# Waiting for finished stores on GpSimd instead of TensorE, and loading SyncE's step numbers with limits, in a graph network kernel

## The chip, the cores and the metric

The kernel runs on one core of a Trainium2 chip. Times are device microseconds (us) of one execution; the time of a kernel is the median of its runs. One execution was taken with the hardware profiler; its span reaches from the first to the last instruction.

## The reference

Four graph layers run over 3125 nodes with 256 features and 100,000 edges, sorted by destination: a weighted sum over neighbours, two attention convolutions with batch normalisation, an attention layer of four heads, and a normalised convolution. The stage that is changed prepares the first and the last layer:

```python
h = jnp.maximum(_layernorm(x, axis=-1), 0.0)
x = x + _L0_gnn_ref(h, edge_weight, src, dst)    # segment_sum(edge_weight[:, None] * h[src], dst)
...
coef = dinv[src_sl] * dinv[dst_sl]               # last layer
agg = segment_sum(x[dst_sl] * coef[:, None], src_sl)
```

Both are done as products with dense matrices over (destination, source) pairs: one holds how many edges a pair has, one the sum of their weights.

## The kernel before

The function `build_matrices` builds these matrices in 1440 **steps**. A step takes a window of 128 edges and one group of five destination nodes (640 groups, `NSUB`; a group has as many steps as windows touch it). For each step

- ScalarE makes, for four steps at a time, a 0/1 tile of a part of the source index (lines L641 and L648, semaphore `placed`);
- GpSimd, in `weigh`, copies the edge attributes beside it (L630) and multiplies the tile by the edge weights (L631, semaphores `carried` and `weighed`). These tiles lie in a ring of four, `rhs`;
- VectorE compares an edge's row key with the row numbers (L700; ScalarE does it for one step in eight);
- TensorE multiplies the two tiles (L689) into one of four PSUM banks, after a wait for the addition four steps earlier (`done`);
- VectorE adds the product to what the previous step left (L705) in place `u` of a ring of 32 places, `kept`.

When the last step of a group is added, SyncE stores the place of that step to HBM in two pieces (`store`, L612: 112 and 13 partitions), counted by the semaphores `stored[q]`, four in turn. SyncE's program is written out, not looped. For each block of 16 stores it first loads 16 numbers of steps and then 16 numbers of places into registers (`stores_of`, L600); each store waits for its step (L610). Eighteen small loads of later tables are strewn in.

VectorE's program is also written out. TensorE, GpSimd and ScalarE go through loops of 45 turns of 32 steps (`pipelined`, eight calls of a stage for four steps each; its L105 is the loop). Every 16 steps someone must make sure that the ring's places which are written next have been stored: a table `room_needed` has for these pauses four counts, one for each `stored[q]`. It asks for the stores of all groups before that of 16 steps ago. In the kernel before TensorE loads the eight counts of a turn (`room_of`, L668) and waits in `multiply` (L679).

The stage runs from about 95 to 1030 us. It ends in a barrier of all engines after the last store has landed. The next stage reads the matrices back (L800). These lines say how a wait stands in the program of an engine:

```python
sp.wait_ge(done, steps)                    # store: a register's value
pe.wait_ge(stored[q], of[q])               # multiply: at two of the eight calls of a turn
after(act, product, t4, 4, 4)              # place: the ring of four tiles
```

A load of register values with `min_val` and `max_val` writes behind the load a check of each value at run time: a condition from register operations and an instruction that asserts it. With `skip_runtime_bounds_check_because` the limits are only noted, and nothing is written.

Of the kernel before, what the change touches and what calls it, by code (L numbers as in the profile page):

```python
# [55 lines left out]
NSUB = NP // SUB  # L56
SROWS = SUB * NB
SU, KU, PAUSE = 32, 16, 16
# [3 lines left out]
HELD = SU  # L62
# [6 lines left out]
def flat(ap):  # L69
    return ap.rearrange("p a c -> p (a c)")  # L70
# [504 lines left out]
def build_matrices(nc, m, a, name):  # L575

    with stage_of(nc, name) as (st, block):
        keyed, key_gap, keyed_act = st.sem("keyed"), st.sem("key_gap"), st.sem("keyed_act")
        measured, placed, carried, weighed, product, done = (
            st.sem(k) for k in ("measured", "placed", "carried", "weighed", "product", "done"))  # L580
        stored, cleared, numbered = st.sems("stored", 4), st.sem("cleared"), st.sem("numbered")
        rows_read = st.sem("rows_read")
        rows = [(t[:, :], a[k].partition_broadcast(P)) for k, t in m.bc.items()]
        rows += [(t[:, r, :], a[k][r].partition_broadcast(P)) for k, t in m.We_bc.items() for r in (0, 1)]
        numbers = m.ps[7][:, 0:P]
        t = m.steps
        rhs, pick, gap, kept = t["rhs"], t["pick"], t["gap"], t["kept"]

        def col(table, g):
            return table[:, bass.ds(g, 1)]  # L590

        @block.sync
        def _(sp):
            for q in range(4):
                sp.sem_inc(stored[q], 32)

            def stores_of(first, n, turn):
                got = []
                for r, (least, most) in enumerate(((1, STEPS), (0, HELD - 1))):
                    _, values = nc.values_load_multi_w_load_instructions(  # L600
                        t["stores"][r][:, bass.ds(first, n)], engines=[mybir.EngineType.SP], min_val=least, max_val=most,
                        skip_runtime_bounds_check_because="a step is at most the last one, a place of the ring below its length")
                    got.append(values)
                return list(zip(*got))

            def store(k, u, turn, of):
                steps, place = of
                q = u % 4
                sp.wait_ge(stored[q], 32 * nth(u, turn, 4, KU))
                sp.wait_ge(done, steps)  # L610
                for lo, hi in ((0, SPLIT), (SPLIT, SROWS)):
                    sp.dma_start(t["pairs"][k * SROWS + lo:k * SROWS + hi, :], kept[lo:hi, bass.ds(place, 1), :].rearrange(  # L612
                        "p s c -> p (s c)")).then_inc(stored[q], 16)
                if k % 8 == 7 and k // 8 < len(rows):
                    sp.dma_start(*rows[k // 8]).then_inc(rows_read, 16)

            straight([(0, store)], stores_of, NSUB, KU)
            for q in range(4):
                sp.wait_ge(stored[q], 32 * (NSUB // 4 + 1))
            sp.wait_ge(rows_read, 16 * len(rows))  # L620

        @block.gpsimd
        def _(pool):
            nc.gpsimd.memset(kept[:, :, EXTRA + 3:AW], 0.0).then_inc(cleared, 1)
            nc.gpsimd.memset(kept[:, HELD - 1, 0:EXTRA + 3], 0.0).then_inc(cleared, 1)  # L625

            def weigh(t4, u, turn, of):
                q = u % 4
                pool.wait_ge(placed, t4 + 1)
                nc.gpsimd.tensor_copy(rhs[q][:, :, EXTRA:EXTRA + 3], t["attr"][:, bass.ds(t4 * 4, 4), :]).then_inc(carried, 1)  # L630
                nc.gpsimd.tensor_tensor(rhs[q][:, :, P:2 * P], rhs[q][:, :, 0:P], last(t["weight"][:, bass.ds(t4 * 4, 4)], P),  # L631
                                        ALU.mult).then_inc(weighed, 1)

            pipelined(pool, [(0, weigh)], None, STEPS // 4, SU // 4)

        @block.scalar
        def _(act):
            def distance(t4, u, turn, of):
                after(act, placed, t4, 2)
                for j in range(4):  # L640
                    ins = nc.scalar.activation(gap[u % 2][:, j, :], m.irow[:, :], ACT.Abs, bias=col(t["low"], t4 * 4 + j))  # L641
                ins.then_inc(measured, 1)

            def place(t4, u, turn, of):
                q = u % 4
                act.wait_ge(measured, t4 + 1)
                after(act, product, t4, 4, 4)
                nc.scalar.activation(rhs[q][:, :, 0:P], gap[u % 2], ACT.Relu, scale=-1.0, bias=m.one[:, 0:1]).then_inc(placed, 1)  # L648

            def key_distance(t4, u, turn, of):  # L650
                if u % 2:
                    after(act, product, t4, 2, 4)
                    nc.scalar.activation(pick[7], m.irow[:, :], ACT.Abs, scale=-1.0,
                                         bias=col(t["key"], t4 * 4 + 3)).then_inc(key_gap, 1)

            def pick_row(t4, u, turn, of):
                if u % 2:
                    act.wait_ge(key_gap, turn * (SU // 8) + u // 2 + 1)
                    nc.scalar.activation(pick[7], pick[7], ACT.Relu, scale=-1.0, bias=m.one[:, 0:1]).then_inc(keyed_act, 1)

            pipelined(act, [(2, key_distance), (0, distance), (2, pick_row), (1, place)], None, STEPS // 4, SU // 4)

        @block.tensor
        def _(pe):
            def room_of(first, n, turn):
                got = [None] * n
                if not isinstance(turn, int):
                    _, values = nc.values_load_multi_w_load_instructions(  # L668
                        flat(t["room_needed"][:, bass.ds(turn * (SU // PAUSE), SU // PAUSE), :]),
                        engines=[mybir.EngineType.PE], min_val=32, max_val=32 * (NSUB // 4 + 1),  # L670
                        skip_runtime_bounds_check_because="32 for each store and 32 more, so it is positive")
                    for k in range(SU // PAUSE):
                        got[k * PAUSE // 4] = values[4 * k:4 * k + 4]
                return got

            def multiply(t4, u, turn, of):
                if of is not None:
                    for q in range(4):
                        pe.wait_ge(stored[q], of[q])  # L679
                pe.wait_ge(carried, t4 + 1)  # L680
                pe.wait_ge(weighed, t4 + 1)
                for j in range(4):
                    if u % 2 and j == 3:
                        pe.wait_ge(keyed_act, turn * (SU // 8) + u // 2 + 1)
                    else:
                        pe.wait_ge(keyed, turn * (SU // 8 * 7) + u // 2 * 7 + u % 2 * 4 + j + 1)
                    if not isinstance(t4, int) or t4:
                        pe.wait_ge(done, t4 * 4 + (j - 3))
                    nc.tensor.matmul(m.ps[j][:, 0:EXTRA + 3], pick[(u * 4 + j) % 8], rhs[u % 4][:, j, :],  # L689
                                     start=True, stop=True).then_inc(product, 1)  # L690

            pipelined(pe, [(0, multiply)], room_of, STEPS // 4, SU // 4)

        @block.vector
        def _(dve):
            def pick_rows(g, u, turn, of):
                if g % 8 == 7:
                    return
                after(dve, product, g, 8)
                nc.vector.tensor_scalar(pick[u % 8], numbers, t["key"][:, g:g + 1], None, ALU.is_equal).then_inc(keyed, 1)  # L700

            def add(g, u, turn, of):
                dve.wait_ge(product, g + 1)
                after(dve, done, g, 1)
                nc.vector.scalar_tensor_tensor(kept[:, u, 0:EXTRA + 3], kept[:, (u - 1) % HELD, 0:EXTRA + 3],  # L705
                                               t["same"][:, g:g + 1], m.ps[u % 4][:, 0:EXTRA + 3], ALU.mult,
                                               ALU.add).then_inc(done, 1)

            nc.vector.tensor_copy(numbers, m.irow[:, :]).then_inc(numbered, 1)
            dve.wait_ge(numbered, 1)  # L710
            dve.wait_ge(cleared, 2)
            straight([(0, pick_rows), (4, add)], None, STEPS, SU)
# [1302 lines left out]
```

## Time and profile before

| | us |
|---|---|
| three runs | 6479.65, 6481.76, 6489.5 |
| their median | 6481.76 |
| span of the profiled execution (first to last instruction) | 6476.5 |

The profiled execution has no time of its own beside its span; the span is 5.3 us below the median of the runs. In the profile PE is TensorE's multiplication and PEld its loading of weights, DVE is VectorE, ACT ScalarE, POOL GpSimd and SP SyncE. Instructions of an engine's sequencer (register operations, waits on semaphores, loads of registers, issues of transfers) do not count as busy time; in the views they carry a q, as SPq and PEldq. The names of tiles are those of the memory that a tile shares: `kept` appears as xr, `rhs` as zs, ohT and off, `pick` as locrow, `room_needed` as gath, the two lists of stores as prob and acc.

### The profile page before, as it was taken

The numbers are of one execution on the slowest core, as the hardware profiler recorded it, in microseconds if no ns is written. First come the engines' busy times: TensorE is split into PE (matmuls) and PEld (weight loads), VectorE is DVE, ScalarE is ACT, GpSimd is POOL, SyncE is SP. The second block draws the span as 40 slices with busy tenths as digits, with TensorE's granted clock in tenths as the row PEclk, the third lists the DMA queues.
The fourth block names the chain that finished last, engine by engine and source line by source line (L and its number), as shares of the span: only waits on it lengthen the run. The fifth ranks groups of instructions, "written<-read, shape, count | busy, mean of one in ns | idle before, by whom it ended". The sixth has DMA issues, their size and how long they took to land. (4 is left out here: it accounts for less than half of the span.)

```text
span 6476.5 us, 112764 instructions
## 1 busy us (share of the span) xinstructions
PE 4962.1 (77%) x28202; PEld 3616.4 (56%) x28559; DVE 4612.1 (71%) x17132; ACT 3308.1 (51%) x8567; POOL 3157.0 (49%) x3441
## 2 busy tenths in 40 slices
PE   4999999957777877784777777778377666667799
PEld 2444446835555655562656555556255555555588
DVE  8999993446777777775777677777477777777721
ACT  5888882025555555542555555555255555555520
POOL 2444446625555555532555555563255555555400
PEclk9999999979999999997999999999699999999999
DMA  2233347834444444422444444442233333333264
GB/s 57 62 90 103 114 119 262 308 96 99 105 103 106 105 106 106 107 64 64 104 102 105 104 102 105 105 107 66 65 98 100 101 101 102 101 100 101 74 161 115
DMA packets 606518, 695.46 MB, mean 107 GB/s; under 512 B 243043, under 2 KB 512656, under 8 KB 599802
## 3 DMA queue, kind: packets, MB, share of 16 engines
q0 software_dynamic: 128832, 362.75, 22.4%
q1 hardware_dynamic: 477370, 329.75, 18.5%
q14 instruction: 270, 2.21, 0.1%
q8 instruction: 46, 0.75, 0.0%
HBM read 589.91 MB, written 102.19 MB: 107 GB/s over the span
## 5 line engine op out<-in xcount | busy, mean ns | idle before, releaser
L982 POOL DMA_INDIRECT gath<-table,src_col x880 | 845.4, 961 | 892.0 <-issue 623.6
L982 POOL DMA_INDIRECT h<-table,src_col x880 | 840.7, 955 | 584.4 <-issue 584.4
L1121 PE MATMUL psum<-xr 128*128 x3520 | 1040.5, 398 | 36.1 <-ACT xr L1083 18.8
L1070 ACT CAST rows<-psum 128x128 bf16<-128x128 f32 x440 | 116.7, 265 | 1200.9 <-remote 762.6
L705 DVE SCALAR_TENSOR_TENSOR xr<-xr,gath,psum 128x259 f32<-128x259 f32 x1440 | 685.8, 476 | 27.1 <-PE psum L689 5.7
L1206 POOL DMA_INDIRECT gath<-table,src_col x440 | 423.3, 962 | 498.6 <-issue 335.1
L1121 PEld LDWEIGHTS psum<-xr 128*128 128x128 f32 x3520 | 550.5, 197 | 203.0 <-issue 54.3
L1007 DVE TENSOR_REDUCE seen<-psum 128x1 f32<-128x512 f32 x440 | 303.6, 690 | 496.2 <-PE psum L1132 357.4
L1001 DVE SCALAR_TENSOR_TENSOR zs<-zs,mean 128x256 f32<-128x256 f32 x1760 | 649.6, 423 | 0.0
L1206 POOL DMA_INDIRECT h<-table,src_col x440 | 421.9, 959 | 298.8 <-issue 298.8
L1122 PE MATMUL psum<-We,eaT 128*128 128x256 bf16 x1760 | 489.4, 278 | 0.0
L1141 PE MATMUL psum<-gath,prob 128*128 128x257 f32 x1760 | 432.9, 390 | 61.1 <-DVE acc L1053 52.5
L641 ACT ACTIVATE xr<-irow,gath 128x128 f32<-128x128 f32 x1440 | 457.3, 388 | 32.3 <-ACT zs L648 6.9
L1141 PE MATMUL psum<-h,prob 128*128 128x257 f32 x1760 | 430.0, 388 | 56.7 <-DVE acc L1053 37.0
L689 PE MATMUL psum<-zs,locrow 128*128 128x259 f32 x1440 | 414.4, 415 | 67.0 <-POOL zs L631 22.1
L1132 PE MATMUL psum<-rows,tilesel 128*128 128x128 bf16 x1760 | 175.0, 223 | 352.0 <-ACT rows L1070 298.1
L737 PE MATMUL psum<-h,xr 128*128 128x256 f32 x1900 | 420.1, 381 | 22.9 <-ACT h L281 13.1
L700 DVE TENSOR_SCALAR locrow<-psum,acc 128x128 f32<-128x128 f32 x1260 | 434.0, 345 | 0.3 <-POOL xr L625 0.3
L994 DVE TENSOR_TENSOR zs<-psum,gath 128x1024 f32<-128x1024 f32 x220 | 269.4, 1224 | 231.3 <-remote 156.2
L1141 PEld LDWEIGHTS psum<-gath,prob 128*128 128x128 f32 x1760 | 324.2, 194 | 141.9 <-issue 87.1
L1141 PEld LDWEIGHTS psum<-h,prob 128*128 128x128 f32 x1760 | 322.0, 193 | 133.2 <-issue 74.6
L737 PEld LDWEIGHTS psum<-h,xr 128*128 128x128 f32 x1900 | 363.7, 191 | 52.8 <-issue 1.1
(330 smaller groups left out, 11867.1 us busy)
## 6 DMA issues: line engine op xcount, KB each, us to landing
locrow<-g_locb SPq DMA_DIRECT2D x660, 128.0 KB
pairs<-xr SPq DMA_DIRECT2D x640, 115.5 KB
xr<-pairs SPq DMA_DIRECT2D x13, 1716.0 KB
gath<-table,src_col POOLq DMA_INDIRECT x1320
h<-table,src_col POOLq DMA_INDIRECT x1320
xr<-pairs SPq DMA_DIRECT2D x25, 832.0 KB
acc<-pairs SPq DMA_DIRECT2D x12, 1716.0 KB
xr<-pairs SPq DMA_DIRECT2D x13, 1584.0 KB
```

The costliest lines, as they stand in the source:

```text
L641: ins = nc.scalar.activation(gap[u % 2][:, j, :], m.irow[:, :], ACT.Abs, bias=col(t["low"], t4 * 4 + j))
L689: nc.tensor.matmul(m.ps[j][:, 0:EXTRA + 3], pick[(u * 4 + j) % 8], rhs[u % 4][:, j, :], start=True, stop=True).then_inc(product, 1)
L700: nc.vector.tensor_scalar(pick[u % 8], numbers, t["key"][:, g:g + 1], None, ALU.is_equal).then_inc(keyed, 1)
L705: nc.vector.scalar_tensor_tensor(kept[:, u, 0:EXTRA + 3], kept[:, (u - 1) % HELD, 0:EXTRA + 3], t["same"][:, g:g + 1], m.ps[u % 4][:, 0:EX ...
L737: mm = nc.tensor.matmul(sums_of(m, half, hb), lhs(i, hb), m.h[:, db, :], start=False, stop=(db == NB - 1 and (hb % 2 == 1 or hb == n - 1)))
L982: pool.indirect_dma_start(m.gath[r][:, j, :], None, table, bass.IndirectOffsetOnAxis(m.src_col[r][:, j:j + 1], 0)).then_inc(gathered[r], 16)
L1001: ins = nc.vector.scalar_tensor_tensor(m.zs[q][:, j, :], m.zs[q][:, j, :], 0.0, m.att_relu[:, :], ALU.max, ALU.mult, accum_out=m.dots[:, j ...
L1007: nc.vector.tensor_reduce(m.seen[:, 0:1], shown_ps[:, :], AX.X, ALU.max).then_inc(seen, 1)
L1121: nc.tensor.matmul(zb[q][:, j, :], m.hot[r][:, j, :], blk(m.xr, b, 0, D), start=True, stop=False)
L1122: mm = nc.tensor.matmul(zb[q][:, j, :], m.eaT[r][:, e], m.We12[c][:, :], start=False, stop=True)
L1141: mm = nc.tensor.matmul(sum_ps[:, 0:WA], m.prob[:, 0, j * P:(j + 1) * P], m.gath[u % RG][:, j, 0:WA], start=(j == 0), stop=(j == T - 1))
L1206: pool.indirect_dma_start(m.gath[r][:, j, :], None, table, bass.IndirectOffsetOnAxis(m.src_col[r][:, j:j + 1], 0)).then_inc(gathered[r], 16)
```

## The change

GpSimd loads the counts of `room_needed` and waits for the stores, at the head of `weigh`; TensorE does neither any more. The counts are loaded without a reason to skip their check. SyncE's two loads of a block are written as two calls instead of a loop; that of the step numbers no longer has a reason to skip the check, that of the places keeps one.

```diff
             def stores_of(first, n, turn):
-                got = []
-                for r, (least, most) in enumerate(((1, STEPS), (0, HELD - 1))):
-                    _, values = nc.values_load_multi_w_load_instructions(
-                        t["stores"][r][:, bass.ds(first, n)], engines=[mybir.EngineType.SP], min_val=least, max_val=most,
-                        skip_runtime_bounds_check_because="a step is at most the last one, a place of the ring below its length")
-                    got.append(values)
-                return list(zip(*got))
+                _, steps = nc.values_load_multi_w_load_instructions(
+                    t["stores"][0][:, bass.ds(first, n)], engines=[mybir.EngineType.SP], min_val=1, max_val=STEPS)
+                _, places = nc.values_load_multi_w_load_instructions(
+                    t["stores"][1][:, bass.ds(first, n)], engines=[mybir.EngineType.SP], min_val=0, max_val=HELD - 1,
+                    skip_runtime_bounds_check_because="a place of the ring is below its length")
+                return list(zip(steps, places))
...
         @block.gpsimd
...
+            def room_of(first, n, turn):
+                got = [None] * n
+                if not isinstance(turn, int):
+                    _, values = nc.values_load_multi_w_load_instructions(
+                        flat(t["room_needed"][:, bass.ds(turn * (SU // PAUSE), SU // PAUSE), :]),
+                        engines=[mybir.EngineType.Pool], min_val=32, max_val=32 * (NSUB // 4 + 1))
+                    for k in range(SU // PAUSE):
+                        got[k * PAUSE // 4] = values[4 * k:4 * k + 4]
+                return got
+
             def weigh(t4, u, turn, of):
                 q = u % 4
+                if of is not None:
+                    for k in range(4):
+                        pool.wait_ge(stored[k], of[k])
                 pool.wait_ge(placed, t4 + 1)
...
-            pipelined(pool, [(0, weigh)], None, STEPS // 4, SU // 4)
+            pipelined(pool, [(0, weigh)], room_of, STEPS // 4, SU // 4)
...
         @block.tensor
-            def room_of(first, n, turn):
...
             def multiply(t4, u, turn, of):
-                if of is not None:
-                    for q in range(4):
-                        pe.wait_ge(stored[q], of[q])
                 pe.wait_ge(carried, t4 + 1)
...
-            pipelined(pe, [(0, multiply)], room_of, STEPS // 4, SU // 4)
+            pipelined(pe, [(0, multiply)], None, STEPS // 4, SU // 4)
```

## Rows read from the trace of the kernel before

**Rows 1.** Busy time of each engine (instructions), clock, DMA share, GB/s, in one stretch.
```profile
700.00:850.00 150.00, 140.49 (x464) 71.82 (x464) 146.43 (x435) 126.45 (x349) 68.76 (x116) 1.00 0.39 115
```

**Rows 2.** Line L705: durations min/median/max, first and last start; idle before it, until.
```profile
L705 DVE SCALAR_TENSOR_TENSOR xr<-xr,gath,psum x1440: 470/475/486, 95.4 to 1029.7; 128x259 f32<-128x259 f32 x180
...
  PE psum L689: 5.7, 6
  issue: 2.2, 11
```

**Rows 3.** SyncE's waits (us, times, longest): 335:455, 455:575, 575:695, 695:815, 815:935, 935:1031.
```profile
SPq L610 <- DVE xr L705: 35.5, 54, 1.3
SPq L610 <- DVE xr L705: 24.2, 52, 1.1
SPq L610 <- DVE xr L705: 13.6, 37, 0.8
SPq L610 <- DVE xr L705: 5.5, 15, 0.6
SPq L610 <- DVE xr L705: 0.9, 3, 0.4
SPq L619 <- DMA pairs<-xr: 1.2, 1, 1.2
```

**Rows 4.** Line L612: store issues in the same stretches (durations ns, first and last start).
```profile
L612 SPq DMA_DIRECT2D pairs<-xr x153: 310/311/724, 334.9 to 453.9; - x153
L612 SPq DMA_DIRECT2D pairs<-xr x176: 310/311/527, 455.4 to 574.8; - x176
L612 SPq DMA_DIRECT2D pairs<-xr x195: 310/311/678, 574.8 to 694.5; - x195
L612 SPq DMA_DIRECT2D pairs<-xr x210: 310/310/687, 695.0 to 814.9; - x105
L612 SPq DMA_DIRECT2D pairs<-xr x214: 310/310/487, 814.9 to 934.9; - x107
L612 SPq DMA_DIRECT2D pairs<-xr x172: 310/310/539, 934.9 to 1028.6; - x172
```

**Rows 5.** Lines L600, L610 and L612, the whole stage: SyncE's instructions.
```profile
L600 SPq TENSOR_LOAD <-prob x40: 1140/1221/1369, 89.9 to 1011.1; - x40
L600 SPq TENSOR_LOAD <-acc x40: 972/977/987, 91.1 to 1012.3; - x40
L610 SPq EVENT_SEMAPHORE  x640: 17/17/17, 116.8 to 1028.0; - x160
L612 SPq FUSED_REGOPS  x1280: 46/46/55, 116.9 to 1028.5; - x183
L612 SPq DMA_DIRECT2D pairs<-xr x1280: 304/311/1124, 117.0 to 1028.6; - x183
```

**Rows 6.** Timeline (start, us) of SyncE's last block of 16 stores.
```profile
1013.51 15.41 SPq L612 DMA_DIRECT2D pairs<-xr  x32
```

**Rows 7.** Lines L668 and L680: TensorE's load of counts and its register operations.
```profile
L668 PEldq TENSOR_LOAD <-gath x44: 587/644/839, 114.6 to 1006.4; - x44
L680 PEldq ALU_OP  x308: 32/32/32, 116.9 to 1025.5; - x154
```

**Rows 8.** Timeline around one turn of TensorE's loop, idle time before in brackets.
```profile
506.94 0.20 POOL L630 COPY zs<-acc 128x12 f32 x1 [1.98 <-ACT zs L648]
507.09 1.04 POOL L631 TENSOR_TENSOR zs<-zs,gath 128x512 f32<-128x512 f32 x1
...
510.50 1.80 PE L689 MATMUL psum<-zs,locrow 128*128 128x259 f32 x7 [1.22 <-DVE xr L705]
...
511.25 0.48 DVE L705 SCALAR_TENSOR_TENSOR xr<-xr,gath,psum 128x259 f32<-128x259 f32 x1
```

**Rows 9.** Timeline at the last pause of the stage.
```profile
1018.71 5.45 PE L689 MATMUL psum<-zs,locrow 128*128 128x259 f32 x16 [1.58 <-DMA pairs<-xr]
...
1019.60 0.48 DVE L705 SCALAR_TENSOR_TENSOR xr<-xr,gath,psum 128x259 f32<-128x259 f32 x1 [0.42 <-PE psum L689]
```

More of the change, by code:

```diff
@@ L664, in _ @@
         def _(pe):
-            def room_of(first, n, turn):
[L666 to L674, printed above, removed]
             def multiply(t4, u, turn, of):
-                if of is not None:
-                    for q in range(4):
-                        pe.wait_ge(stored[q], of[q])
                 pe.wait_ge(carried, t4 + 1)
```

## The prediction

> **What bounds the kernel now.** The change touches one stage, the building of the dense pair matrices, so I read that stage alone, first through the busy time of the engines in one stretch of it. VectorE works 146.43 of 150 us, TensorE 140.49, GpSimd 68.76 [rows 1]. A busy share does not yet say what sets the pace, so the next view is that of the line of the additions: over the whole stage VectorE stood idle before them for 5.7 us because of TensorE and 2.2 us for no reason that shows [rows 2]. Two conclusions. VectorE sets the pace, one step each 0.65 us. And whoever relieves TensorE can win at most 5.7 + 2.2 = 7.9 us, 0.12% of 6476.5 us, less than the 0.2% (13 us) that a measurement of this kernel can tell from no change.
>
> One engine never counts as busy: SyncE, which issues the stores and does all of its work in its sequencer. For it I read its waits by stretch [rows 3] beside its issues in the same stretches [rows 4]. A wait of line L610 on the addition is free time of SyncE: it is ahead and has nothing to store. That time shrinks from 35.5 us (335 to 455 us) over 24.2, 13.6 and 5.5 to 0.9 us (815 to 935 us); from 935 us on no such row is left, SyncE only works off what has piled up. The reason stands in the counts: 153 store issues in the first of these stretches, 214 in the fifth (two issues for each store). At the end both queues run out together: the last addition starts at 1029.7 us and takes 0.47 [rows 2]; the last store is issued at 1028.6 us and takes 0.31 [rows 4, 5], and SyncE waits 1.2 us more for its landing [rows 3], so until 1030.1. The stage ends by whichever is later. SyncE is thus a second bound that today just ties with VectorE.
>
> **The change part by part.**
>
> *TensorE loses its loads and waits.* 44 loads of 0.644 us [rows 7] and eight semaphore waits a turn go away. At a turn TensorE stood still for 1.22 us; the additions of VectorE went on without an idle entry at 511.25 [rows 8]. This pause was covered: value between 0 and 7.9 us; I take 0, since the engine behind it did not stop.
>
> *GpSimd gets them.* Per turn one load, between TensorE's 0.644 us and the dearest kind on SyncE, 1.22 us [rows 5, 7]; eight checks (price below, 0.17 each, at most 0.33), 1.4 to 2.6 us; eight waits whose values have long been reached, some 0.4 us. Together 2.4 to 4.2 us. The cover: GpSimd sits idle 1.98 us before its copy at 506.94, is done at 507.09 + 1.04 = 508.13, and TensorE multiplies with that tile at 510.50, 2.37 us later [rows 8]. 1.98 + 2.37 = 4.35 us hold even the dear end, without the reserve behind TensorE. I take 0. Were this cover gone, every us of lateness would count 44 times.
>
> *The wait moves forward in the chain.* Behind a waiting GpSimd stand its copy and multiplication (0.20 + 1.04 us, rows overlapping to 1.19), then TensorE, then VectorE; before, only the last two. So a store that is really late costs up to 1.2 us more each time. Before, one such wait can be seen with its damage: 1.58 us of TensorE at 1018.71 and 0.42 of VectorE [rows 9]. Late stores come only where SyncE is behind, and there the time that the stores take is counted below; I take 0, the bound for the last wait is 1.2 us.
>
> *SyncE's step numbers are loaded with limits.* The two loads of a block of 16 stores stay (1.22 and 0.98 us [rows 5]), in the same order. But the step numbers no longer name a reason to skip the check, so that behind the load each of the 16 values is compared with 1 and 1440 and an assertion is issued: 640 checks on SyncE, 352 on GpSimd. The trace shows none, for both loads of today skip them; the price must come from neighbours. A store is five instructions: wait 0.017, twice a register operation of 0.046 and a DMA issue of 0.311 us [rows 5], 0.731 together. In a block without waits 32 issues span 15.41 us [rows 6], 0.963 a store; so (0.963 - 0.731) / 5 = 0.046 us pass between two instructions. An instruction thus costs 0.063 (like the wait) to 0.092 us (like the register operation). For a check: below, one instruction like the cheapest, 0.063; above, three comparisons that are not fused, each like TensorE's ALU operation of 0.032 us [rows 7] plus 0.046, and an assertion of 0.092: 0.33. Nothing about it can be a gain. I take a fused register operation, 0.092, and an assertion halfway between the two kinds, 0.077: **0.17 us a store**, since register operations on SyncE's line appear only in fused form.
>
> The sum, stretch by stretch: stores (half the issues of rows 4) x 0.17, minus the free time (rows 3), never below zero.
> 335 to 455: 76.5 x 0.17 = 13.0 < 35.5, so 0. 455 to 575: 88 x 0.17 = 15.0 < 24.2, so 0. 575 to 695: 16.6 - 13.6 = 3.0. 695 to 815: 17.9 - 5.5 = 12.4. 815 to 935: 18.2 - 0.9 = 17.3. From 935: 14.6. Sum 47.3 us, or +0.73%.
> This does not stay in SyncE: the ring holds 32 steps, so VectorE can run only so far ahead until a wait for stores holds it; and the stage's barrier waits for the last store anyway. The profiled execution would go from 6476.5 to 6523.8 us. The median of the three runs, 6481.76, lies 5.3 us above that span; with the same offset I predict 6481.76 + 47.3 = **6529 us**.
>
> **The rivals.**
>
> *The check is nearly free, no measurable change.* Place: SyncE behind its load. With 0.063 the same sum gives 1.1 + 5.8 + 5.4 = 12.3 us, 6494 us; below about 0.065 us a store it stays under 13 us. For it: the shortest row on SyncE is 0.017 us. Against it: 0.046 us lie between any two instructions, and a condition with two limits plus an assertion is at least two. 10%.
> The Trainium skill, page "Runtime: NRT & Kernel Launch", section "Instruction fetch mechanics", names an issue floor of about 20 cycles an instruction; at SyncE's 1.2 GHz (page "Trainium Kernel Development and Optimization", section "NeuronCore Architecture") that is, as an estimate, 17 ns, and two instructions would cost 0.033 us a store and 5 us in all. The trace agrees with the 17 ns as the duration of the shortest instruction, not as the price of one; by that rule alone I give this rival 3 of its 10%.
>
> *A light check.* Two of the cheapest instructions, 0.126: 7.7 + 12.6 + 10.8 = 31 us, 6513 us; a single one that costs 0.092 lies between this and the first rival. 12%.
>
> *A dear check.* Nothing fused, 0.33: 4.8 + 18.6 + 29.2 + 34.4 + 28.4 = 115 us, 6597 us. For it: three operations for one condition. It would also use up the cover on GpSimd. 14%.
>
> *GpSimd becomes late.* If its turn takes 6 us instead of at most 4.2, 1.65 us stick out 44 times; where SyncE is behind anyway this is swallowed, over the first 480 us (23 turns of 20.9 us, 32 steps of 0.65) it adds 38 us to the 47: 6567 us. Against it: the 4.35 us of cover. 4%.
>
> *Faster.* It would take free checks and all of VectorE's idle time won back, and even then 7.9 us are less than 13. 2%.
>
> **How the numbers follow.** Forecast 58% (0.14 to 0.24 a store: 35 to 75 us by the same sum, 6517 to 6557), nearly free 10%, light 12%, dear 14%, GpSimd late 4%, faster 2%. The range goes from the cheapest single instruction, 6494, to the dear bound, 6600 (115 us and the 1.2 of the last wait). Slower: 58 + 12 + 14 + 4 = 88%; same 10%; faster 2%.
>
> **What would show it.** Right: on SyncE 640 new instructions or pairs at the load of the step numbers, some 2.7 us of them behind each of 40 load pairs; SyncE's waits on additions fall from the sums of rows 3 towards nothing already at 575 us; idle entries of VectorE appear in the second half of the stage, at pauses 16 steps apart, with GpSimd waiting for stores ahead of them; the stage ends near 1077 instead of 1030 us, while every later stage keeps its length. Wrong: if SyncE still has waits after 815 us, the check is cheaper than taken; if idle entries of VectorE come each 20.9 us from the start of the stage, it is GpSimd's turn; if the first 500 us get shorter, TensorE's pauses mattered.

## The result, and the profile after

| | before | after |
|---|---|---|
| median of 4 runs each (before: the three above and one more), us | 6483.43 | 6564.24 |
| lowest and highest, us | 6479.65 to 6489.5 | 6561.06 to 6569.16 |
| span of the profiled execution, us | 6476.5 | 6567.4 |

The ratio is 1.0125, with a 95% interval of 1.0111 to 1.014: the kernel became slower by 80.8 us. The prediction had said slower, 6529 us, with a range of 6494 to 6600.

The view of the stretches comes first (engines as in [rows 1]: PE, PEld, DVE, ACT, POOL, then the granted clock, DMA share and GB/s). Up to 550 us the pace has not changed, VectorE works 146 of 150 us as in [rows 1]; from 700 us on it works only 125 and 120, and TensorE's multiplication, ScalarE and GpSimd work less as well.

```profile
250.00:400.00 150.00, 146.64 (x464) 69.40 (x464) 146.59 (x436) 126.55 (x349) 68.65 (x116) 1.00 0.28 80
400.00:550.00 150.00, 146.18 (x463) 69.34 (x462) 146.38 (x434) 126.37 (x348) 68.13 (x116) 1.00 0.32 94
...
700.00:850.00 150.00, 124.12 (x389) 73.31 (x388) 125.37 (x366) 104.92 (x291) 55.76 (x96) 0.89 0.33 97
850.00:1000.00 150.00, 118.16 (x371) 69.32 (x371) 120.32 (x352) 102.93 (x284) 55.66 (x96) 0.89 0.33 97
```

No counted engine fills its stretch any more. The engine that does is again the one that never counts as busy. SyncE's waits for an addition (in all, times, longest) in the stretches of [rows 3] are, after the change, these for 335 to 455 and 455 to 575 us; from 575 us on there is no such row, only the last wait for landings:

```profile
SPq L609 <- DVE xr L703: 15.2, 23, 1.2
SPq L609 <- DVE xr L703: 1.7, 5, 0.4
...
SPq L618 <- DMA pairs<-xr: 1.2, 1, 1.2
```

What SyncE does instead stands in its lines (durations in ns min/median/max, first and last start). The first three groups are its load of step numbers with the new instructions, the load of places, and a store; then come GpSimd's load of counts, and the additions with VectorE's idle time before them:

```profile
L598 SPq FUSED_REGOPS  x640: 147/147/187, 90.6 to 1097.1; - x160
L598 SPq SEQ_ASSERT  x640: 18/18/37, 90.8 to 1097.3; - x160
L598 SPq TENSOR_LOAD <-prob x40: 1157/1222/1299, 89.3 to 1092.0; - x40
...
L600 SPq TENSOR_LOAD <-acc x40: 974/977/994, 95.1 to 1097.3; - x40
...
L609 SPq EVENT_SEMAPHORE  x640: 17/17/17, 116.1 to 1112.9; - x160
...
L611 SPq FUSED_REGOPS  x1280: 46/46/56, 116.1 to 1113.4; - x183
L611 SPq DMA_DIRECT2D pairs<-xr x1280: 304/311/1955, 116.2 to 1113.5; - x183
...
L629 POOLq FUSED_REGOPS  x352: 147/147/179, 109.2 to 1079.0; - x176
L629 POOLq SEQ_ASSERT  x352: 18/18/28, 109.4 to 1079.1; - x176
L629 POOLq TENSOR_LOAD <-gath x44: 562/567/837, 108.4 to 1076.7; - x44
...
L703 DVE SCALAR_TENSOR_TENSOR xr<-xr,gath,psum x1440: 469/475/486, 94.8 to 1116.6; 128x259 f32<-128x259 f32 x180
...
  PE psum L687: 81.6, 44
  issue: 2.0, 10
```

A check is the two instructions that the prediction had assumed, one fused register operation and one assertion for each of 640 values. The assertion is as short as a wait (18 ns), but the fused operation takes 147 ns, three times the 46 ns of those that a store needs. With the time between instructions the trace has 0.190 us from the start of the fused operation to that of the assertion and 0.062 to the next check: 0.252 us a check. The rows say about the same: the last load of steps and the last load of places start 5.3 us apart, before 1.2 us [rows 5], and 4.1 / 16 is 0.26. Loads and stores kept their durations. SyncE's pace in stretches where it waits for nothing gives the same price. These are its loads of step numbers, one for each 16 stores, before from 935 to 1020 us and after from 695 to 1000 us (first and last start):

```profile
L600 SPq TENSOR_LOAD <-prob x5: 1214/1226/1228, 940.5 to 1011.1; - x5
L598 SPq TENSOR_LOAD <-prob x14: 1214/1226/1237, 698.7 to 982.6; - x14
```

A block of 16 stores takes (1011.1 - 940.5) / 4 = 17.65 us before and (982.6 - 698.7) / 13 = 21.84 after, 0.26 us a store more.

VectorE's idle time because of TensorE rose from 5.7 us [rows 2] to 81.6, and the last addition ends at 1117.1 instead of 1030.2 us. What follows the stage took 5450.3 us, before 5446.3.

How SyncE's lateness reaches VectorE is seen in the timeline (start, duration, engine, line; idle time before it and what ended it in brackets), in a pause late in the stage and, ahead of it, at a turn of the loop where SyncE had little time to spare left; the row behind them is GpSimd's wait instructions at that turn, the longer of the two 1971 ns:

```profile
466.35 0.19 POOL L642 COPY zs<-acc 128x12 f32 x1 [4.17 <-ACT zs L660]
466.49 1.04 POOL L643 TENSOR_TENSOR zs<-zs,gath 128x512 f32<-128x512 f32 x1
466.81 0.48 DVE L703 SCALAR_TENSOR_TENSOR xr<-xr,gath,psum 128x259 f32<-128x259 f32 x1
467.86 3.44 PE L687 MATMUL psum<-zs,locrow 128*128 128x259 f32 x14 [1.06 <-POOL zs L642]
468.11 0.47 DVE L703 SCALAR_TENSOR_TENSOR xr<-xr,gath,psum 128x259 f32<-128x259 f32 x1
...
841.47 0.20 POOL L642 COPY zs<-acc 128x12 f32 x1 [6.49 <-DMA pairs<-xr]
842.99 5.45 PE L687 MATMUL psum<-zs,locrow 128*128 128x259 f32 x16 [3.83 <-POOL zs L642]
843.73 0.48 DVE L703 SCALAR_TENSOR_TENSOR xr<-xr,gath,psum 128x259 f32<-128x259 f32 x1 [2.52 <-PE psum L687]
851.26 0.20 POOL L642 COPY zs<-acc 128x12 f32 x1 [5.23 <-DMA pairs<-xr]
```

```profile
L640 POOLq EVENT_SEMAPHORE  x2: 17/994/1971, 464.0 to 464.1; - x2
```

At 841.47 GpSimd had waited for a store, so TensorE stood 3.83 us and VectorE 2.52 us. At 466.35 GpSimd stood 4.17 us to load, check and wait, 1.97 us of them in the wait instruction for stores, and TensorE stood 1.06; the additions of VectorE show no idle entry.

### The profile page after: what moved, and what is told of

Read it like the earlier page. It is cut to its first block and busy times, and to the rows that moved or that the text cites. A ratio compares the mean times of both kernels' runs of the same rounds, so it can differ in the third digit from the quotient of the medians.

```text
span 6567.4 us, 114749 instructions
## 1 busy us (share of the span) xinstructions
PE 4998.6 (76%) x28202; PEld 3649.4 (56%) x28559; DVE 4624.2 (70%) x17132; ACT 3301.7 (50%) x8567; POOL 3149.4 (48%) x3442
## 3 DMA queue, kind: packets, MB, share of 16 engines
q0 software_dynamic: 128832, 362.75, 22.2%
## 5 line engine op out<-in xcount | busy, mean ns | idle before, releaser
L703 DVE SCALAR_TENSOR_TENSOR xr<-xr,gath,psum 128x259 f32<-128x259 f32 x1440 | 685.9, 476 | 107.5 <-PE psum L687 81.6
L687 PE MATMUL psum<-zs,locrow 128*128 128x259 f32 x1440 | 470.5, 454 | 115.9 <-POOL zs L642 94.8
L687 PEld LDWEIGHTS psum<-zs,locrow 128*128 128x128 f32 x1440 | 262.8, 212 | 320.7 <-issue 157.1
```

## The experiments

Two theories stood against each other. The first: SyncE is a second bound, and each 0.1 us more for a store shows, less the free time that SyncE still had. The rival: the wait on GpSimd, with its load and checks, is what delays the chain. Between them stands a third: SyncE's stores are late, and the wait's place on GpSimd makes each late store cost more. In each run the times are compared with runs of the kernel before on the same chip, in the same session (medians of before there: 6478.34 us for e1 to e4, 6477.36 for e5 and e6, 6461.19 for e7 to e9).

**SyncE's step numbers without a check (e1).** The check is skipped as before, and of each number the lower 16 bits are loaded (the upper ones are zero); GpSimd stays as in the kernel after.

```diff
-                    t["stores"][0][:, bass.ds(first, n)], engines=[mybir.EngineType.SP], min_val=1, max_val=STEPS)
+                    halves(t["stores"][0])[:, bass.ds(first, n), 0], engines=[mybir.EngineType.SP], min_val=1, max_val=STEPS,
+                    skip_runtime_bounds_check_because="a step is at most the last one")
```

> SyncE reads the lower 16 bits of each step number, so that no check is written; GpSimd keeps its load, its checks and its waits. If SyncE's checks are the whole loss: back to the time before, 6483 us within 13 us, the last addition near 1030 us, SyncE's free time before 1030 us back near 230 us. If the wait on GpSimd is the loss or a part of it: it stays near 6564 us, or between the two, with idle time of VectorE at pauses 16 steps apart.

Measured: 6519.52 us, ratio 1.0062 (1.004 to 1.0084). Half of the loss stayed, and the load's own row says why:

```profile
L603 SPq TENSOR_LOAD <-prob x40: 3424/3507/3682, 89.5 to 1048.8; - x40
```

The load of 16 strided halves takes 3.507 us instead of 1.222, which is 0.143 us a store. The run thus did not take the cost away, it made it smaller, and the sum of the prediction with 0.143 gives 0.3 + 9.5 + 14.4 + 12.3 = 36.6 us; the medians differ by 41. SyncE's waits in the stretches from 335 and from 455 us were

```profile
SPq L615 <- DVE xr L709: 24.9, 39, 1.3
...
SPq L615 <- DVE xr L709: 10.3, 27, 1.0
```

where [rows 3] less 76.5 and 88 stores of 0.143 leave 24.6 and 11.6. This speaks for SyncE; it does not yet clear GpSimd.

**No checks at all (e2).** As the run above, and GpSimd's counts are read in the same way (`halves3` is the same view of a table with one dimension more).

```diff
-                        flat(t["room_needed"][:, bass.ds(turn * (SU // PAUSE), SU // PAUSE), :]),
-                        engines=[mybir.EngineType.Pool], min_val=32, max_val=32 * (NSUB // 4 + 1))
+                        flat(halves3(t["room_needed"])[:, bass.ds(turn * (SU // PAUSE), SU // PAUSE), :, 0]),
+                        engines=[mybir.EngineType.Pool], min_val=32, max_val=32 * (NSUB // 4 + 1),
+                        skip_runtime_bounds_check_because="32 for each store and 32 more, so it is positive")
```

> As e1, and GpSimd's counts are read as 16 bits too, so that it has no check either; its load and its waits stay. If SyncE's checks are the whole loss: the same as e1, 6483 us within 13 us. If the checks of GpSimd's turn cost something (0.227 us each, 352 of them, 80 us if none were covered): below e1 by what is not covered.

Measured: 6524.72 us, ratio 1.0061 (1.0038 to 1.0084), the same as the run above: nothing was won. It is a weak test, since the eight checks were traded for a dearer load, 2.067 us instead of 0.567:

```profile
L640 POOLq TENSOR_LOAD <-gath x44: 1812/2067/2648, 109.2 to 1036.6; - x44
```

**The waits back on TensorE, SyncE's checks kept (e3).** `room_of` and the four waits stand in TensorE's program again, as before, only with the 16-bit load.

```diff
             def weigh(t4, u, turn, of):
                 q = u % 4
-                if of is not None:
-                    for k in range(4):
-                        pool.wait_ge(stored[k], of[k])
...
             def multiply(t4, u, turn, of):
+                if of is not None:
+                    for q in range(4):
+                        pe.wait_ge(stored[q], of[q])
```

> SyncE's checks stay as in the changed kernel; the load of counts (16 bits, no check) and the waits for stores go back to TensorE. If SyncE's checks are the whole loss: 6564 us within 13 us, nothing is won back. If the wait's place on GpSimd is the loss: 6483 us. If late stores cost up to 1.2 us more each because GpSimd's work stands behind the wait: 54 times 1.2, up to 65 us below 6564.

Measured: 6614.14 us, ratio 1.0218 (1.0185 to 1.0252), slower than the whole change. The edit carried a cost of its own:

```profile
L672 PEldq TENSOR_LOAD <-gath x44: 1917/2068/2695, 114.0 to 1123.0; - x44
```

TensorE's load takes 1.42 us more than in [rows 7], and already the first 160 additions take 113.2 us instead of 104.4, some 1.8 us for each of five turns. So its time does not isolate SyncE's checks. What it does show: behind TensorE there is no room for another 1.4 us a turn, while behind GpSimd a whole load with eight checks fits. The 0.4 us by which a turn lost more than the load grew stays unexplained.

Its later stretches say more. From 695 us on SyncE has no wait for an addition here either, and from 695 to 1000 us its loads of step numbers come as far apart as in the kernel after:

```profile
L603 SPq TENSOR_LOAD <-prob x14: 1216/1222/1235, 697.4 to 981.4; - x14
```

That is (981.4 - 697.4) / 13 = 21.85 us a block, after the change 21.84. Where SyncE sets the pace, it made no difference whether TensorE or GpSimd waits for the stores; that speaks against the third theory. This stage ends 41 us later than in the kernel after, and the first 640 additions account for nearly all of it: 455 us against 415.

**Places checked too (e4).** Twice the suspected cost.

```diff
-                    t["stores"][1][:, bass.ds(first, n)], engines=[mybir.EngineType.SP], min_val=0, max_val=HELD - 1,
-                    skip_runtime_bounds_check_because="a place of the ring is below its length")
+                    t["stores"][1][:, bass.ds(first, n)], engines=[mybir.EngineType.SP], min_val=0, max_val=HELD - 1)
```

> The place numbers are checked as well: 1280 checks on SyncE in place of 640, 32 in each block, at 0.252 us each (as the profile of the changed kernel shows: 0.147 and 0.018 us and the time between). If SyncE's time bounds the stage: 0.504 us a store less the free time gives 3 us from 335 to 455 us, 20 to 575, 36 to 695, 47 to 815, 53 to 935 and 43 after, together 202 us, so 6685 us. If the loss comes from GpSimd: 6564 us, as now.

Measured: 6714.54 us, ratio 1.0366 (1.0333 to 1.0399): 236 us slower than before. The second check costs what the first does:

```profile
L598 SPq FUSED_REGOPS  x640: 147/147/187, 90.4 to 1241.9; - x160
L598 SPq SEQ_ASSERT  x640: 18/18/37, 90.6 to 1242.1; - x160
...
L600 SPq FUSED_REGOPS  x640: 147/147/152, 96.0 to 1246.9; - x160
L600 SPq SEQ_ASSERT  x640: 18/18/18, 96.2 to 1247.1; - x160
```

Nothing but SyncE's load changed against the kernel after, and the loss nearly trebled: no theory of GpSimd's load and checks alone explains that. The 34 us over the expected value show where the sum is too simple. From 335 to 455 us, where 76.5 stores of 0.504 should just have used up all free time of [rows 3], SyncE still had

```profile
SPq L608 <- DVE xr L702: 11.0, 17, 1.3
```

and yet a group of 160 additions there already took up to 119 us. The sum adds costs over a stretch of 120 us; 32 checks come in one lump of 8 us with two loads of 2.2, while a pause asks for stores of 16 steps ago, which leaves 16 x 0.65 = 10.4 us. That reading is argued from these rows, no run took the lump apart. From 575 us on, where SyncE has no waits, the price fits: from 695 to 1010 us

```profile
L598 SPq TENSOR_LOAD <-prob x12: 1133/1224/1236, 717.7 to 1003.6; - x12
```

gives 26.0 us a block, 4.15 more than the 21.84 of the kernel after, again 0.26 a store.

**One transfer for a store (e5).** To relieve SyncE with its checks kept: 125 partitions in one piece, the semaphores' counts halved.

```diff
-                for lo, hi in ((0, SPLIT), (SPLIT, SROWS)):
+                for lo, hi in ((0, SROWS),):
```

> All checks and the wait on GpSimd stay as in the changed kernel, but each store is one DMA of 125 partitions in place of two of 112 and 13 (the semaphore counts are halved to fit). SyncE saves a register operation and an issue a store, 0.046 + 0.311 and twice 0.046 us between them, 0.45 us, more than the 0.252 of the check. If the loss is SyncE's time, whatever it is spent on: back to 6480 us within 13 us, SyncE's waits on additions reach into the last 100 us of the stage. If the loss comes from the place of the wait on GpSimd or from GpSimd's own checks: it stays above 6500 us. If a DMA of 125 partitions lands much later than one of 112: idle time of VectorE at the pauses although SyncE has free time.

Measured: 6662.69 us, ratio 1.0289 (1.0272 to 1.0306). A miss: the relief brought another bound. SyncE's waits over the whole stage:

```profile
SPq L611 <- DMA pairs<-xr: 357.0, 407, 1.6
SPq L609 <- DVE xr L703: 191.0, 95, 20.0
```

In the kernel after, the first of these rows does not exist. Now SyncE waits 407 times for the landing of the store four before, since four in turn may be under way. SyncE stood idle for about half of the stage, so its time is no longer the only limit, and the run says nothing on what its checks cost in the kernel after.

**A clamp in place of the check (e6).** The step numbers are loaded unchecked from 0 on, and the register expression that a wait uses is bounded from below by 1. GpSimd keeps its load, checks and waits of the kernel after.

```diff
-                    t["stores"][0][:, bass.ds(first, n)], engines=[mybir.EngineType.SP], min_val=1, max_val=STEPS)
+                    t["stores"][0][:, bass.ds(first, n)], engines=[mybir.EngineType.SP], min_val=0, max_val=STEPS,
+                    skip_runtime_bounds_check_because="a step is at most the last one")
+                steps = [smax(x, 1) for x in steps]
```

> SyncE's step numbers are loaded without a check, and each store waits for the larger of the number and 1: one register operation a store, 0.08 to 0.09 us, in place of a check of 0.252. If SyncE's time bounds the stage: 0.085 us a store less the free time gives 3 + 8 + 7, about 18 us above before, some 6497 us. If the wait on GpSimd costs something of its own, that comes on top: over 6510 us.

Measured: 6479.35 us, ratio 1.0004 (0.9991 to 1.0016): the loss is gone, with everything on GpSimd in place. Even the expected rest of 18 us isn't there; in the profile the stage ends 4.9 us later than before, which the interval can't tell from nothing. The clamp is one instruction a store,

```profile
L612 SPq ALU_OP  x640: 33/33/55, 91.9 to 1030.8; - x160
```

but it took the place of the wait's own instruction of 17 ns, and the wait now rides on the next register operation; so by the durations a store costs 0.016 us more, not the 0.085 of a further instruction. SyncE's waits, in the stretches of [rows 3] from 335 to 935 us, are nearly those of before, 0.7 to 3.7 us less in each:

```profile
SPq L614 <- DVE xr L706: 34.0, 54, 1.3
SPq L614 <- DVE xr L706: 20.5, 50, 1.0
SPq L614 <- DVE xr L706: 10.2, 31, 0.7
SPq L614 <- DVE xr L706: 3.0, 10, 0.4
SPq L614 <- DVE xr L706: 0.2, 1, 0.2
```

This is the run that decides: the rival that GpSimd's load, checks and waits are themselves the loss falls.

**GpSimd's load and checks twice, and four times (e7, e8),** on the kernel with the clamp, to measure how much GpSimd could have carried.

```diff
-                    _, values = nc.values_load_multi_w_load_instructions(
+                    for _ in range(2):
+                        _, values = nc.values_load_multi_w_load_instructions(
```

> As e6, but GpSimd loads and checks the eight counts of a turn twice: one round is a load of 0.57 us and eight checks of 0.227 us with the time between them, 2.4 us, so that a turn needs 4.8 us and some 0.4 us of waits. If the cover is 4.35 us, as the prediction had it: 0.85 us stick out 44 times, 37 us, some 6516 us. If TensorE's lead over VectorE is a reserve behind it: 6480 us, no change. If the round already sticks out in e6: 2.4 us more 44 times, 106 us, 6585 us.

> As e7 with four rounds, 9.6 us and 0.4 us of waits a turn. With a cover of 4.35 us: 5.65 us stick out 44 times, 249 us, some 6728 us. With a reserve of about 1.4 us behind it: 187 us, 6666 us. If GpSimd's turn is hidden whatever its length: 6480 us.

Measured: 6530.57 us, ratio 1.0106 (1.0067 to 1.0146), and 6770.11 us, ratio 1.0464 (1.0424 to 1.0504). In the profiles the stage ends at 1079.5 and 1328.1 us, with the clamp alone at 1035.1. From two to four rounds that is (1328.1 - 1079.5) / 2 / 44 = 2.83 us a round and turn; what it has beyond the 2.4 us that a round's instructions take was not separated. The second round added (1079.5 - 1035.1) / 44 = 1.01 by the profiles, which come from two chips, and 1.58 by the medians on one chip (6530.57 - 6461.19 = 69.4, over 44). So 0.8 us (2.4 - 1.58) to 1.8 us (2.83 - 1.01) of it still found cover behind the first round of 2.4 to 2.8: the cover is some 3.2 to 4.6 us, and the 4.35 that the prediction had read from [rows 8] lies within. At such a turn, with one round (e6), two and four, the timeline has

```profile
506.38 0.20 POOL L645 COPY zs<-acc 128x12 f32 x1 [2.23 <-DMA pairs<-xr]
```

```profile
504.10 0.20 POOL L646 COPY zs<-acc 128x12 f32 x1 [4.73 <-DMA pairs<-xr]
...
506.35 0.48 DVE L707 SCALAR_TENSOR_TENSOR xr<-xr,gath,psum 128x259 f32<-128x259 f32 x1 [0.63 <-PE psum L691]
```

```profile
502.19 0.20 POOL L646 COPY zs<-acc 128x12 f32 x1 [9.52 <-ACT off L664]
```

an idle time of GpSimd of 2.23, 4.73 and 9.52 us, about 2.4 to 2.5 more for each round, and with two rounds VectorE begins to stand.

**The waits back on TensorE, with clamps on both engines (e9),** so that neither has checks.

```diff
+                        engines=[mybir.EngineType.PE], min_val=0, max_val=32 * (NSUB // 4 + 1),
+                        skip_runtime_bounds_check_because="32 for each store and 32 more, so it is positive")
+                    values = [smax(x, 1) for x in values]
```

> SyncE as in e6; the load of counts and the waits go back to TensorE, which waits for the larger of each count and 1 (eight register operations a turn of 0.032 us and about 0.06 between, 0.74 us). In e3 a load that took 1.42 us longer on TensorE slowed each turn by about 1.9 us, so TensorE has no reserve there: 0.74 to 1.2 us 44 times, 33 to 53 us above e6, 6512 to 6532 us. If TensorE's pause is covered, as the prediction had it: 6480 us.

Measured: 6484.55 us, ratio 1.002 (0.9998 to 1.0041); the interval holds no change. In the profile the stage ends at 1039.1 us, 4 us later than with the waits on GpSimd (e6, on another chip). Less than expected: eight operations a turn,

```profile
L682 PEldq ALU_OP  x352: 32/33/42, 115.3 to 1026.3; - x176
```

cost about 0.1 us a turn, so TensorE's turn has some room, though not the 1.4 us of e3. How much lies between stays open.

## Why the prediction was right, and where its size was off

**TensorE's relief is worth nothing: right.** The additions from the 1st to the 640th took 416 us before and 415 after (160 at a time: 104.4, 103.9, 103.8, 103.8 and 104.2, 103.8, 103.8, 103.5). Nothing was won where SyncE had time to spare.

**GpSimd's turn is covered: right.** The price was 2.4 to 4.2 us, and the trace gives about 2.4 for load and checks (0.6 to the first check, from there 0.178 + 0.049 = 0.227 for each of eight); a round more cost 2.83 in the stage. The cover was taken as 4.35; the runs with more rounds put it between some 3.2 and 4.6. The clamp run shows the whole of it at no cost that the interval can tell.

**The wait moved forward: right as a channel, and no cost of its own.** With the clamp the ratio is 1.0004; its last 160 additions took 110.3 us (before 104.2), where the last stores of the stage are late, and more than these 6 us the place of the wait can't have cost there. Where the checks bind, e3 has the same pace with the waits on TensorE. In the kernel after, the lateness does pass through GpSimd to TensorE and VectorE, at pauses 16 steps apart (841.47 and 851.26), as foretold.

**SyncE's check: the mechanism right, the term mis-sized.** The prediction took "a fused register operation, 0.092, and an assertion halfway between the two kinds, 0.077", together 0.17 us a store. The assertion came out at 0.062, the fused operation at 0.190: it was priced like those of a store, 46 ns, but one that compares a value with two limits takes 147. This one term is the miss. The same sum, stretch by stretch, with 0.252 for 0.17:

| stretch, us | stores x 0.252 | free time before | left free by the sum | measured | loss |
|---|---|---|---|---|---|
| 335 to 455 | 19.3 | 35.5 | 16.2 | 15.2 | 0 |
| 455 to 575 | 22.2 | 24.2 | 2.0 | 1.7 | 0 |
| 575 to 695 | 24.6 | 13.6 | 0 | 0 | 11.0 |
| 695 to 815 | 26.5 | 5.5 | 0 | 0 | 21.0 |
| 815 to 935 | 27.0 | 0.9 | 0 | 0 | 26.1 |
| from 935 | 21.7 | 0 | 0 | 0 | 21.7 |

The sum is 79.8 us; the medians differ by 80.8, the ends of the stage in the two profiles by 86.9. The free time that is left in the first two stretches confirms the price by itself. Most of the 7 us between profile and sum is SyncE's own time: at the 0.26 us that its blocks give, the sum is about 83, and its last store is issued 84.9 us later (1113.5 against 1028.6). The other 2 us lie behind that store: the last addition starts 3.1 us after it, before 1.1. TensorE, whose mean granted clock fell to 0.89, is no source of the 84.9, for from 575 us on SyncE waits for no addition.

**The rivals.** 80.8 us lie just above the forecast's own range (35 to 75, a check of 0.14 to 0.24) and below the dear check (115). Nearly free and light checks are excluded by 0.252. "GpSimd becomes late" is excluded by the clamp run, and its price was sound: a round too many shows in every turn. That the issue floor of 20 cycles, which the Trainium skill names on its page "Runtime: NRT & Kernel Launch", section "Instruction fetch mechanics", would make two instructions nearly free is not borne out here: the shortest takes 17 to 18 ns, but 44 ns pass behind it, and one kind takes 147.

## What to carry to other kernels

In these profiles an engine that only issues transfers never counts as busy; its free time is the sum of its waits for work, stretch by stretch, and an instruction added to each of its steps costs nothing until that sum is used up, then its full price; where the cost comes in lumps (e4), some of the free time is lost as well. When a new instruction's kind is in the trace but its content differs, keep the trace's other kinds as bounds and expect the dear side: here the fused operation of the check, which has two limits to compare with, took three times as long. A bound that a wait needs can be had as one register operation, where a checked load costs a quarter of a microsecond for each value.

## What the runs showed of the hardware

- A fused register operation took 46 ns for the registers of a transfer, 55 on GpSimd ahead of its copy, and 147 ns for a condition with two limits, on SyncE and GpSimd alike.
- Loading 16 registers from 16 halves with a gap between them took 3.507 us, from 16 whole numbers in a row 0.977 to 1.222; eight took 2.067 instead of 0.567. The same page and section of the Trainium skill give about 200 ns a register even in bulk; the page speaks of loads from HBM, while the tables here lie in SBUF, the core's own memory. The strided loads come near it (3.507 / 16 = 0.219 us), those in a row stay far below (0.061 to 0.076).
- A store of 125 partitions in one piece made SyncE wait 407 times for landings, where the pieces of 112 and 13 never did. In the traces the last landing of a store comes 5.0 us (median) after its issue with the one piece, 1.9 us after the first issue with the two. Why was not tested.
- TensorE's mean granted clock was 1.00 from 250 to 550 us and 0.89 from 700 to 1000 us, a mean over its levels of 2.4 and 1.2 GHz; in the stretches where it fell TensorE had pauses of several us at the ring (3.83 at 842.99). The kernel with the clamp, without such pauses, kept 1.00 from 700 to 850 us.
- At a turn of a loop the profile can put idle time down to a store that had long landed. In e7 GpSimd's 4.73 us at 504.10 stand against a store, but they are the two rounds: the wait instructions behind them took 17 and 43 ns. The reverse happens too: the 4.17 us at 466.35 stand against ScalarE, and 1.97 of them were a wait for a store. Of the 16 waits of TensorE that the profile of before puts down to stores, 15 lie at a turn, 1.1 to 1.35 us each, and there the wait instructions (L679) follow the one before them without a gap; only at 1018.71 [rows 9] does a gap of 1.4 us stand ahead of them, a wait for a store.
